# Relative-bias matmuls with a query's 64 columns side by side in PSUM, and VectorE's evictions reading them apart

**Profile.** How to read it: one execution, slowest core, us unless ns; L and a number is a source line. 1 busy time by engine, 2 the same in 40 slices (tenths; PEclk the granted TensorE clock), 3 DMA queues, 4 the chain that set the end, 5 groups by cost and what they waited for, 6 DMA issues and landing times.

```text
span 855.0 us, 26029 instructions
## 1 busy us (share of the span) xinstructions
PE 779.9 (91%) x10367; PEld 544.8 (64%) x10367; DVE 582.9 (68%) x1640; ACT 374.3 (44%) x731; POOL 261.3 (31%) x258
## 2 busy tenths in 40 slices
PE   5689899999989988999999999988899789999996
PEld 4477556666655545556565566554566679899986
DVE  8487786666687996868788799887554823333315
ACT  3674121222237414364463654746665334445430
POOL 2590000000086530001211112113677524544540
PEclk9797999999998975869887799788999989999999
DMA  7710131427502973233413334322231448888838
GB/s 213 275 51 1 43 133 49 145 71 244 165 1 67 290 216 98 67 62 93 115 30 108 71 88 112 62 46 67 59 99 54 149 125 252 241 237 256 241 111 271
DMA packets 106752, 108.48 MB, mean 127 GB/s; under 512 B 48540, under 2 KB 92524, under 8 KB 105692
## 3 DMA queue, kind: packets, MB, share of 16 engines
q1 hardware_dynamic: 102332, 98.18, 39.5%
q0 software_dynamic: 4320, 8.89, 3.0%
HBM read 82.51 MB, written 44.45 MB: 148 GB/s over the span
## 4 chain that ended last, share of the span: by engine, by line
PE 61%; DVE 16%; DMA 6%; ACT 5%; issue 5%; POOL 4%; SPq 2%; POOLq 0%; DVEq 0%; ACTq 0%
PE bank L2328 7%; PE bank L2338 7%; DVE sb_arena L1457 6%; PE bank L1919 6%; PE bank L1930 6%; PE bank L1931 5%; PE bank L2068 4%; PE bank L1987 4%; PE bank L2013 3%; PE bank L2036 3%; ACT sb_arena L1011 2%; PE bank L2072 2%; PE bank L2248 2%; PE bank L2018 2%; PE bank L2258 2%
## 5 line engine op out<-in xcount | busy, mean ns | idle before, releaser
L1457 DVE TRANSPOSE_TENSOR_REDUCE sb_arena<-bank 128x16 f32<-128x512 f32 x192 | 120.3, 684 | 20.1 <-PE bank L2036 19.0
L1011 ACT ACTIVATE sb_arena<-bank 128x512 f32<-128x512 f32 x192 | 102.0, 628 | 47.8 <-PE bank L2036 47.8
L1102 ACT ACTIVATE sb_arena<-bank,sb_arena 128x256 f32<-128x256 f32 (+1 forms) x160 | 62.2, 448 | 84.7 <-PE bank L2328 84.1
L937 ACT ACTIVATE sb_arena<-bank 128x512 f32<-128x512 f32 x64 | 38.2, 597 | 138.0 <-PE bank L1931 138.0
L842 POOL DMA_INDIRECT expert_results<-sb_arena x71 | 68.1, 960 | 83.9 <-DVE sb_arena L1777 59.7
L1919 PEld LDWEIGHTS bank<-sb_arena 128*128 128x128 f32 x512 | 66.8, 193 | 40.1 <-issue 27.4
L1919 PE MATMUL bank<-sb_arena 128*128 128x128 f32 x512 | 69.5, 279 | 9.0 <-DVE sb_arena L1283 9.0
L1283 DVE TENSOR_TENSOR sb_arena<-sb_arena,bank 128x512 f32<-128x512 f32 x64 | 43.7, 684 | 45.3 <-ACT sb_arena L937 45.2
L2328 PE MATMUL bank<-sb_arena 128*128 128x256 f32 (+1 forms) x320 | 71.0, 366 | 2.5 <-DMA sb_arena<-in_w 1.4
L1347 DVE SCALAR_TENSOR_TENSOR sb_arena<-bank,sb_arena 128x128 f32<-128x128 f32 x256 | 71.6, 343 | 2.0 <-PE bank L1919 1.9
L834 POOL DMA_INDIRECT dispatched_rows<-sb_arena x64 | 63.7, 996 | 22.5 <-issue 17.7
(11 more groups left out here) (286 smaller groups left out, 1333.4 us busy)
## 6 DMA issues: line engine op xcount, KB each, us to landing
sb_arena<-in_w SPq DMA_DIRECT2D x40, 578.0 KB, 5.1
dispatched_rows<-in_padding SPq DMA_DIRECT2D x8, 2064.0 KB, 9.8
sb_arena<-q_parts SPq DMA_DIRECT2D x8, 512.0 KB, 5.9
sb_arena<-k_parts SPq DMA_DIRECT2D x8, 512.0 KB, 7.1
context_rel<-sb_arena SPq DMA_DIRECT2D x256, 8.0 KB
sb_arena<-expert_results SPq DMA_DIRECT2D x16, 256.0 KB, 6.1
sb_arena<-dispatched_rows SPq DMA_DIRECT2D x31, 129.0 KB, 2.3
q_parts<-sb_arena SPq DMA_DIRECT2D x24, 128.0 KB, 3.1
```

Source lines behind the costliest of these rows:

```text
L1011: nc.scalar.activation(dst, src, ACT.Exp).then_inc(s_ex, 1)
L1457: v.tensor_reduce(dst.rearrange("p h b -> p (h b)"), ring(i, 1, r)[:, :].rearrange("p (b c) -> p b c", c=32), AX, ALU.max, apply_transpose ...
```

**Timings so far.**

| What | Value |
|---|---|
| median of 3 runs | 855.81 us (855.67 to 857.1) |
| span of the profiled execution | 855.0 us |
| PE busy | 779.9 us (91%) |
| DVE busy | 582.9 us (68%) |
| ACT busy | 374.3 us (44%) |
| matmuls of the bias banks (L1987) | 2048, 63.9 us busy, first at 286.9 us, last at 548.4 us |
| first eviction (L1447) | 64, 43.6 us busy, 690 ns median, 20.7 us idle before them for L1987 |
| second eviction (L1449) | 64, 44.2 us busy, 691 ns mean |

**Task.**

```
scores = einsum('bhqd,bhkd->bhqk', q, k)                        # 16 heads of 8
rel_idx = clip(pos[None, :] - pos[:, None], -32, 32) + 32
rel = rel_emb[rel_idx]                                          # [q, k, 8]
scores = scores + einsum('bhqd,qkd->bhqk', q, rel)
scores = where(causal, scores, -1e18)
attn = softmax(scores)
ctx = einsum('bhqk,bhkd->bhqd', attn, v) + einsum('bhqk,qkd->bhqd', attn, rel)
```

**Patch.** Inside a bank, the order of the 512 columns turns from (head group, block, query) to (query, head group, block). A query's matmul then writes one run of 64 columns (in the last four banks of a pair eight runs of 7 columns, one column apart), where it wrote columns 8 floats apart. The two evictions write the same places in BH and BL in the same order as before, and so read the bank with a step of 64 floats between neighbouring queries.

```diff
@@ bias_out, VectorE @@
                 for g in banks:
                     at = slice(8 * g, 8 * g + 8)
-                    src = bank[5 + g % 2][:, :].rearrange("p (m x) -> p m x", x=8)
+                    src = bank[5 + g % 2][:, :].rearrange("p (x m) -> p m x", x=8)
                     dve.wait_ge(s_gen, i * BG + g + 1)
                     v.tensor_copy(BH[k][:, :, at], src).then_inc(s_bh, 1)
                     dve.wait_ge(s_bh, i * BG + g + 1)
                     v.tensor_tensor(BL[k][:, :, at], src, BH[k][:, :, at], ALU.subtract).then_inc(s_bl, 1)
@@ relative_scores, TensorE @@
                 kind = g // 4
-                out = bank[5 + g % 2][:, :].rearrange("p (g b x) -> p g b x", g=PH, x=8)[:, :, 0:BLK - kind, :]
+                out = bank[5 + g % 2][:, :].rearrange("p (x g b) -> p g b x", g=PH, x=8)[:, :, 0:BLK - kind, :]
                 queries = QG[k][:, :, :].rearrange("p g (b q) -> p g b q", q=REL)[:, :, kind:BLK, :]
                 for x in range(8):
                     q = g % 4 * 8 + x
                     first = BX - 32 * kind - q
                     for a in range(4):
                         rows = slice(32 * a, 32 * a + 32)
                         ins = mm(out[rows, :, :, x], GTB[rows, first:first + 32], queries[rows, :, :, q],
                                  start=True, stop=True, skip_group_check=True)
                 ins.then_inc(s_gen, 1)
```

**Forecast.** It took a ring of TensorE, ScalarE and VectorE in each pair's second score round to bound the kernel. 17 us gained on the path, less about 5 us, gave 12 us net: 844 us, from 828 to 858.

**Effect.** Run time went up by 1.4%.

The kernel became slower: 870.16 us (median of 4 runs, 862.3 to 870.58) against 856.09 us, a ratio of 1.0141 with a 95% interval of 1.0101 to 1.0182. In a repeat, with more runs of the kernel before beside it, the same changed kernel came to 1.0074 (1.0028 to 1.012), so its cost lies nearer to 7 us than to 14.

What follows compares the result with a forecast made beforehand.

Steps and rivals of the forecast that it cites:

- The output's step holds the bias matmuls back: Second score rounds, TensorE: output 8 floats apart slows the bias matmuls; 64-column runs bring a bank to 0.4 to 0.5 us.
- the prediction's quarter of the possible pace: TensorE's bias matmuls: they run at about a quarter of the pace that four tiles side by side can have.
- the weighted values also read apart and keep their pace: Sign from TensorE's weighted-value matmuls: their moving operand is read apart without slowing, so the bias matmuls' output was blamed.
- About 0.55 us less a bank, half of it on the path, 12 us net: Bias banks: some 35 us of TensorE time over 64 banks, 17 us on the path, less about 5 us.
- the 24 exponentials of 0.63 us leave a round about 3 us to shrink: ScalarE in each pair's second score round: its exponentials limit how far the round can shorten, to about 3 us.
- VectorE's evictions may take 0.13 us more for reading apart: VectorE's 128 evictions of 0.69 us: reading the bank apart adds 17 us of VectorE, mostly where it has slack.
- the rival (864 us): Queries' reads or serial tiles set the pace, nothing gained; evictions' extra 17 us, half on the path; slower 0.14.

**Why the prediction was wrong.**

**The main cause.** The kernel lost about 6 to 8 us (14 us in the first runs) because TensorE was granted 1.2 GHz for more of the attention's second rounds, the rounds of scores that feed the exponentials, and it is the matmuls' new output order that draws the clock down. With only the matmuls' output changed the kernel took 863.87 us, 1.0% over the kernel before; with only VectorE's evictions changed it took 856.61 us, no difference. Six second rounds took 88.5 and 88.8 us in two traces of the kernel before, and 93.6 and 94.6 us in two of the kernel after. DVE and ACT were as busy as before in them. A round took 14.5 us at a granted clock of 0.90 in the kernel before and at 0.84 in the kernel after; at 0.55 it took 16.8 us.

**The output's step holds the bias matmuls back; a bank falls from 1.04 to 0.4 or 0.5 us.** This is the step that failed. A bank still takes 1.04 us. The output does have a cost, but the read of the queries, which lie 32 bf16 apart, has a larger one, and the two don't add: the slower of them sets the pace. This shows in the period, the time from one query's four matmuls to the next query's. With the queries read from neighbouring columns it fell from 110 to 56 ns with the old output, and to 29 ns with the new one, so the prediction's quarter of the possible pace was about right and only its cause was wrong. The trace of the kernel before already held the sign: there the period is 110 ns at 1.2 GHz and at 2.4 GHz, so it can't be the array's own pace, whereas the output's cost doubles at half clock (56 to 107 ns). The prediction took the cost to be the output's because the weighted values also read apart and keep their pace; but those read pairs of neighbouring floats, not single bf16. In the Trainium skill, Advanced Engine Details and Errata, "Memory Cachelines", an access that goes to another 16-byte line of SBUF each time is slower, and any PSUM pattern that isn't contiguous slows matmuls. The periods agree with both: 110 against 56 ns for the read, 56 against 29 ns for the output once the read no longer hides it.

**About 0.55 us less a bank, half of it on the path, 12 us net.** This term was wrong even where the matmuls did become fast. With the queries read from neighbouring columns and the old output a bank took 0.63 us at full clock, yet the kernel took 857.71 us, 0.9997 of the kernel before. In a second round's chain of waits the share of the bias matmuls fell from 30.2% to 11.5%, and that of the exponentials rose from 22.8% to 41.8%; the projection, which in that round ran at 1.2 GHz, rose from 7.5% to 13.0%. The prediction held that the 24 exponentials of 0.63 us leave a round about 3 us to shrink. They would add up to 15.1 us, more than the 14.5 us that a round takes at a clock of 0.90. But neighbouring ones overlap, and ScalarE is busy for 12.2 us of the 14.5. That leaves 2.3 us, and in the kernel with the faster reads none of the six rounds was shorter than 14.3 us. How much of the missing gain went to the exponentials and how much to the clock (a median of 0.8985 against 0.9075) was not separated. A share of a chain tells who is waited for now, not what is next in line.

**VectorE's evictions may take 0.13 us more for reading apart.** They take 681 or 682 ns and 691 ns, before and after. The comparison came from a ScalarE copy that writes apart as well. This part of the rival (864 us) was wrong, though its other part, that the queries' reads set the pace, was right; that its time came close is luck, as the cost came by the clock.

**The clock was not in the sum at all.** What the new output takes from the array can be read with the queries read from neighbouring columns: at 1.2 GHz a query needs 107 ns of it in the old order and 53 ns in the new. In the real kernel the period stays 110 ns in both, so by this estimate the same stretch holds about half the array's work. In two kernels with such reads, which ran nearly in step up to 409 us of their traces, the granted clock of the next 5 us was 0.80 with the old output and 0.50 with the new. PE busy does not tell the two apart: in the 5 us before it was 4.72 and 4.74 us. That the lighter use of the array is what the clock answers to is an inference from these rows; what the runs show is that the new output order alone brings the lower clock. The Trainium skill, TensorE: Matmul & The Clock Gate, "Part 1: The HAM clock gate", has the hardware set the clock by how busy TensorE has been; the inference fits that, and the traces show only two levels, 1.2 and 2.4 GHz. Whether other work on the array in its place would bring the clock back was not tried.

**The size.** Of the 12.6 us between the first two spans, 3.5 us were there before any changed instruction ran. From the first pair's first row maxima to the eighth pair's, which takes in the second rounds of seven pairs, the kernel before took 240.6 and 239.4 us in two traces and the kernel after 246.0 and 246.1 us: 5.4 and 6.7 us more. The rest of the span differed by 7.2 us in the first two traces and by -0.8 us in the second two. Single runs scatter with the clock (850.3 to 863.42 us for the kernel before), and the ratios from more runs, 1.0074 for the whole change and 1.01 for the matmuls' output alone, are the better measure of the change.

**What to carry to other kernels.**

Before a slow matmul is put down to one operand, compare its period at the two clock levels. Here the one that doubled at half clock was the output's (56 to 107 ns), the one that stayed was the read's (110 ns), and only the slower of the two was worth mending. Ask what is next in line before taking a share of the chain as gain. And look at the granted clock before and after: a new output order that made no stage shorter cost time here by the clock alone.

**What the runs showed of the hardware that was not expected.**

- Four 32x32 matmuls with a bf16 operand read at a step of 64 bytes take 110 ns for 64 columns, at either clock; the same with neighbouring columns take 29 ns at 2.4 GHz and 53 ns at 1.2 GHz, and with an output 8 floats apart 56 and 107 ns.
- VectorE reads PSUM at a step of 64 floats as fast as in order (682 and 681 ns for 128x512).
- A change that alters no instruction's length at full clock can cost 6 to 8 us of 857 by the clock alone: the median granted clock was 0.9075 with the old output and 0.887 with the new.
